# Layer 1's windowed attention: seven slots for each tile of queries instead of eight, with the score banks split four and two

**Profile.** One profiled execution on the slowest core, in us unless ns is written; L12 is line 12 of the kernel. 1 busy time (PEld: TensorE's weight loads), 2 busy tenths in 40 slices (PEclk: granted clock), 3 DMA queues, 4 the chain that ended last, 5 costly groups with the idle time before them and its releaser, 6 DMA issues. The chain is left out here.

```text
span 3330.2 us, 46679 instructions
## 1 busy us (share of the span) xinstructions
PE 3162.4 (95%) x15444; PEld 1835.6 (55%) x15445; DVE 1959.4 (59%) x4751; ACT 1568.6 (47%) x3527; POOL 710.9 (21%) x847
## 2 busy tenths in 40 slices
PE   8899998898999989999998999999999999999999
PEld 4455555555666663333334666665555666666555
DVE  6999996452111136666664878875322777776332
ACT  5666662221222225666665666664221655655221
POOL 1000002542000024555533322321001211211111
PEclk9999999899999999999999999999999999999999
DMA  9800004003111120111101000000001000000000
GB/s 332 286 1 1 1 1 154 31 29 108 46 46 44 46 83 23 29 29 29 29 13 40 10 8 10 10 7 31 0 0 34 8 10 11 8 8 5 14 13 26
DMA packets 114253, 134.09 MB, mean 40 GB/s; under 512 B 14478, under 2 KB 100342, under 8 KB 113786
## 3 DMA queue, kind: packets, MB, share of 16 engines
q1 hardware_dynamic: 106042, 109.54, 10.1%
q0 software_dynamic: 7872, 21.77, 2.1%
q10 hardware_dynamic: 128, 0.10, 0.0%
HBM read 60.30 MB, written 60.83 MB: 36 GB/s over the span
## 5 line engine op out<-in xcount | busy, mean ns | idle before, releaser
L1801 DVE CUSTOM_DVE_ANT_0 sb_win_masked<-ps_win_pss,sb_win_around 128x384 f32<-128x384 f32 (+1 forms) x512 | 256.4, 538 | 178.2 <-PE ps_win_pss L1929 175.9
L2438 PE MATMUL ps_loc_psa<-sb_stk_w,sb_loc_hT 128*128 128x512 f32 x768 | 351.4, 607 | 2.7 <-ACT sb_loc_hT L2194 2.7
L2227 ACT ACTIVATE sb_loc_pr<-ps_loc_psw,sb_loc_nb,sb_loc_sc 128x256 f32<-128x256 f32 x512 | 281.2, 568 | 119.0 <-DVE sb_loc_nb L2359 119.0
L1929 PE MATMUL ps_win_pss<-sb_win_kT,sb_win_q 32*128 32x384 f32 (+1 forms) x1024 | 230.8, 522 | 36.1 <-DVE sb_win_qtok L1801 34.2
L1663 ACT ACTIVATE sb_win_pT<-ps_win_pst 128x512 f32<-128x512 f32 x368 | 200.1, 595 | 125.6 <-PE ps_win_pst L1940 105.2
L2438 PEld LDWEIGHTS ps_loc_psa<-sb_stk_w,sb_loc_hT 128*128 128x128 f32 x768 | 142.3, 192 | 179.8 <-issue 179.8
L749 PE MATMUL ps_rec_psp<-sb_rec_hT,sb_rec_w 128*128 128x512 f32 x512 | 233.0, 599 | 0.8 <-DVE sb_keep_modf L504 0.8
L2675 ACT ACTIVATE sb_mlp_gl<-ps_mlp_ps,sb_stk_col 128x512 f32<-128x512 f32 x96 | 66.0, 687 | 331.1 <-PE ps_mlp_ps L2767 331.1
L2721 DVE SCALAR_TENSOR_TENSOR sb_mlp_hid<-ps_mlp_ps,sb_stk_col,sb_mlp_gl 128x512 f32<-128x512 f32 (+1 forms) x112 | 75.1, 673 | 243.0 <-ACT sb_mlp_gl L2675 242.7
L2140 POOL TENSOR_TENSOR sb_loc_t<-sb_loc_t 128x512 f32<-128x512 f32 x64 | 81.4, 1272 | 620.4 <-DVE sb_loc_t L2308 620.4
L1352 DVE TENSOR_TENSOR sb_exp_hid<-ps_exp_ps,sb_exp_act_f 128x512 f32<-128x512 f32 x71 | 49.1, 692 | 279.3 <-PE ps_exp_ps L1386 279.3
(11 more groups left out here) (355 smaller groups left out, 6668.3 us busy)
## 6 DMA issues: line engine op xcount, KB each, us to landing
sorted_tokens<-sb_rec_blank SPq DMA_DIRECT2D x9, 4224.0 KB, 30.4
sb_exp_rows<-sorted_tokens SPq DMA_DIRECT2D x71, 128.0 KB, 2.0
expert_results<-sb_exp_res SPq DMA_DIRECT2D x71, 128.0 KB, 1.7
sb_moe_w_in<-in_L_ffn_w_in_eDF SPq DMA_DIRECT2D x8, 512.0 KB, 10.7
sb_moe_w_sw<-in_L_ffn_w_swiglu_eDF SPq DMA_DIRECT2D x8, 512.0 KB, 10.8
sb_exp_w_out<-in_L_ffn_w_out_eFD POOLq DMA_DIRECT2D x8, 512.0 KB, 9.0
sb_stk_angles<-in_angles SPq DMA_DIRECT2D x32, 128.0 KB
sb_stk_xs_b<-sb_stk_y SPq DMA_DIRECT2D x64, 63.5 KB
```

Of the source, the lines that this page charges most:

```text
L1801: nc.vector.tensor_tensor_reduce(masked[:, pair % 2, j, 0:keys], pss[:, (n + j) % PLAIN, 0:keys], around[:, first:first + keys], 1.0, -3e3 ...
L1929: nc.tensor.matmul(pss[:, n % PLAIN, 0:len(keys) * P], q[rows, u % RINGS, g], kT[rows, keys[0]:keys[-1] + 1].rearrange("p a n -> p (a n)") ...
L2227: e = nc.scalar.activation(pr[:, hf, h], psw[:, hf, h // 2, h % 2 * 256:h % 2 * 256 + 256], ACT.Exp, scale=sc8[:, b, hh:hh + 1], bias=nb[: ...
L2438: t = nc.tensor.matmul(psa[:, c], hT[:, b, k, 1 - k:P + 1 - k], w[:, k, c * 512:(c + 1) * 512], start=(k == 0), stop=(k == KD - 1))
```

**Timings so far.**

| what | value |
|---|---|
| median time of three runs | 3323.56 us (3322.09 to 3326.98) |
| the profiled execution, its own time | 3331.93 us |
| its span | 3330.2 us |
| mean granted TensorE clock | 0.978 |
| PE busy / DVE / ACT / POOL | 95% / 59% / 47% / 21% |
| turned products (L1940), first and last start | 1257.0 and 1775.5 us |
| one step of a tile with three key tiles, slot 2 to slot 2 | 1555.20 to 1571.87 us, 16.67 us |
| starts of slots 2 to 7, 0, 1 in it | 1555.20, 1557.27, 1559.82, 1561.95, 1563.86, 1566.19, 1568.25, 1569.95 us |
| PE waiting for DVE in 1300 to 1760 us (L1929, PE's own row / weight loads' row) | 28.0 us, 81 times / 127.6 us, 203 times |

**Computes.**

```python
W = 2 * WIN + 1                       # WIN = 128
Q = (x @ Wq.T).reshape(B, S, HKV, G, HEAD_DIM)
K = (x @ Wk.T).reshape(B, S, HKV, HEAD_DIM)
V = (x @ Wv.T).reshape(B, S, HKV, HEAD_DIM)
...
scores = jnp.einsum('bskgd,bswkd->bskgw', Q, K_win) * scale
scores = jnp.where(valid[None, :, None, None, :], scores, jnp.float32(-jnp.inf))
attn = jax.nn.softmax(scores, axis=-1)
out = jnp.einsum('bskgw,bswkd->bskgd', attn, V_win)
out = out.reshape(B, S, HQ * HEAD_DIM)
return out @ Wo.T
```

**Change tried.** A step has seven slots. Slot 0 issues four plain products (pairs 0 and 1) and no turned one; slots 1 to 6 issue two plain and two turned products each. Plain scores get four banks, turned scores two. The second group's value product moves from slot 7 to slot 0 of the next step. The projection moves from slot 3 to slot 2, where the third group's value product is; the copies of its result go to slot 3. The other small products and copies move one slot forward. The filler matmuls (`spin`) of the first steps are five a slot instead of eight and leave out step 0.

```diff
--- before.py
+++ after.py
@@ -1434,7 +1434,7 @@
     RINGS = 3
     TOKENS = 4
     QKV = D + 2 * AKV * AHD
-    PLAIN, TURNED = 3, 3
+    PLAIN, TURNED = 4, 2
     PARTS = 12
     FIRST_ROWS = 3
     GOT = 4
@@ -1482,7 +1482,7 @@
         s_lst, s_lmv, s_lln, s_lrstd, s_lnmr, s_lxn, s_lym = (
             m.sem(f"lead_{n}") for n in "stats mv ln rstd nmr xn ymul".split())
         s_got = [keep["soft"].sem(f"win_got{n}") for n in range(GOT)]
-        SLOTS_PER_UNIT = AH // 2
+        SLOTS_PER_UNIT = AH // 2 - 1
 
         def lanes(u, queue):
 
@@ -1508,6 +1508,10 @@
         def groups_before(u):
 
             return sum(len(key_tiles(n)) for n in range(u))
+
+        def pairs_of(k):
+
+            return (0, 1) if k == 0 else (k + 1,)
 
         def in_order(n):
 
@@ -1703,30 +1707,30 @@
                             normalise(s + 2)
                         if k == 0 and 0 <= s - 1 < NT:
                             place_maxima(s - 1)
-                        if k == 1 and s + 2 < NT:
+                        if k == 2 and s + 2 < NT:
                             modulate(s + 2)
                         if k == 3 and 0 <= s - 2 < NT:
                             copy_output(s - 2)
                         if k == 3 and s - 2 == NT - 1:
                             act.wait_ge(s_logs, NT - 1)
                             move_last_sums()
-                        if k == 4 and s + 2 < NT:
+                        if k == 3 and s + 2 < NT:
                             copy_tokens(s + 2)
-                        if k == 6 and s + 2 < NT:
+                        if k == 5 and s + 2 < NT:
                             copy_queries(s + 2)
-                        if 0 <= s - 1 < NT and 0 <= k - 2 < 2 * len(key_tiles(s - 1)):
-                            exps(s - 1, k - 2)
+                        if 0 <= s - 1 < NT and 0 <= k - 1 < 2 * len(key_tiles(s - 1)):
+                            exps(s - 1, k - 1)
                         if k == 2 and s + 3 < NT:
                             deviation(s + 3)
                         if k == 6 and 0 <= s - 2 < NT:
                             log_sums(s - 2)
-                        if k == 7 and 0 <= s - 2 < NT:
+                        if k == 6 and 0 <= s - 2 < NT:
                             invert_sums(s - 2)
                         if k == 6 and s == NT:
                             lead_deviation()
                         if k == 2 and s == NT + 1:
                             lead_rows()
-                        if k == 7 and s == NT + 1:
+                        if k == 6 and s == NT + 1:
                             pack_last_output()
 
                 def lead_deviation():
@@ -1819,27 +1823,28 @@
 
                 def step(s):
                     for k in range(SLOTS_PER_UNIT):
-                        if k == 4 and s + 2 < NT:
+                        if k == 3 and s + 2 < NT:
                             copy_key_tokens(s + 2)
-                        if k == 7 and s + 2 < NT:
+                        if k == 4 and 0 <= s - 3 < NT:
+                            add_output(s - 3)
+                        if k == 6 and s + 2 < NT:
                             copy_keys(s + 2)
                         if k == 5 and s == -2:
                             combine(2)
                         if k == 6 and s < 0:
                             gate_output_weights(s + 2)
                         if 0 <= s < NT:
-                            maxima(s, k)
+                            for pair in pairs_of(k):
+                                maxima(s, pair)
                         if k == 0 and 0 <= s - 3 < NT:
                             divide(s - 3)
                         if k == 1 and s + 3 < NT:
                             statistics(s + 3)
                         if k == 3 and s + 3 < NT:
                             offsets(s + 3)
-                        if k == 4 and 0 <= s - 3 < NT:
-                            add_output(s - 3)
                         if k == 5 and s == NT:
                             lead_statistics()
-                        if k == 7 and s == NT:
+                        if k == 6 and s == NT:
                             lead_offsets()
 
                 def lead_statistics():
@@ -1984,38 +1989,43 @@
 
                 def step(s):
                     for k in range(SLOTS_PER_UNIT):
-                        turned = 0 <= s - 1 < NT and 0 <= k - 2 < 2 * len(key_tiles(s - 1))
-                        if s <= 0:
-                            spin(nc, ident, pst[:, TURNED - 1], 8)
-                        if s == NT + 1 and k > 5 or s == NT + 2 and k < 2:
+                        turned = 0 <= s - 1 < NT and 0 <= k - 1 < 2 * len(key_tiles(s - 1))
+                        if s < 0:
+                            spin(nc, ident, pst[:, TURNED - 1], 5)
+                        if s == NT + 1 and k > 4 or s == NT + 2 and k < 2:
                             spin(nc, ident, pss[:, 0], 10)
-                        if 0 <= s < NT:
-                            maxima_done(s, k)
+                        plain = pairs_of(k) if 0 <= s < NT else ()
+                        for pair in plain:
+                            maxima_done(s, pair)
                         if turned:
-                            exps_done(s - 1, k - 2)
+                            exps_done(s - 1, k - 1)
+                        if k == 0:
+                            for pair in plain:
+                                scores(s, pair, 0)
+                                scores(s, pair, 1)
                         for j in range(2):
-                            if 0 <= s < NT:
-                                scores(s, k, j)
+                            if k and plain:
+                                scores(s, plain[0], j)
                             if turned:
-                                scores_turned(s - 1, k - 2, j)
+                                scores_turned(s - 1, k - 1, j)
                         if k == 0 and 0 <= s - 1 < NT:
                             turn_maxima(s - 1)
+                        if k == 0 and 0 <= s - 2 < NT:
+                            values(s - 2, 1)
                         if k == 1 and s + 2 < NT:
                             turn_input(s + 2)
                         if k == 2 and 0 <= s - 2 < NT and len(key_tiles(s - 2)) == 3:
                             values(s - 2, 2)
-                        if k == 3 and s + 2 < NT:
+                        if k == 2 and s + 2 < NT:
                             project(s + 2)
-                        if k == 4 and 0 <= s - 3 < NT:
+                        if k == 3 and 0 <= s - 3 < NT:
                             project_out(s - 3)
+                        if k == 4 and s + 2 < NT:
+                            turn_queries(s + 2)
                         if k == 5 and s + 2 < NT:
-                            turn_queries(s + 2)
-                        if k == 6 and s + 2 < NT:
                             turn_keys(s + 2)
                         if k == 6 and 0 <= s - 1 < NT:
                             values(s - 1, 0)
-                        if k == 7 and 0 <= s - 1 < NT:
-                            values(s - 1, 1)
 
                 spin(nc, ident, pst[:, TURNED - 1], 36)
                 pe.wait_ge(s_w, 48)
```

**Forecast.** TensorE set the pace before; the change tightens its wait for ScalarE's exponentials. Longer full steps add 49 us, shorter first and last steps give back about 6 and issue pauses perhaps 4: 3363 us, range 3340 to 3382.

**Effect.** Slower: a run takes 1.4% more time than it did.

The changed kernel takes 3373.47 us (median of six runs, 3364.01 to 3376.84) against 3326.18 us (median of six, 3322.09 to 3330.15) for the kernel before: a ratio of 1.0139, with a 95% interval of 1.0125 to 1.0154. It is 47 us slower.

The account below looks back on a forecast made before the run.

Parts of the forecast that it names:

- The mechanism: Slots following turned products: with two turned banks, the next slot needs both exponentials of the slot before, not only the first.
- the full steps: Some 27 steps with three key tiles: each 1.8 us longer, together +49 us.
- The saving: Per step: one slot's pair of plain products removed, 0.85 us, and most of the waiting for VectorE.
- The least slot: Slots 1, 3, 4 and 5: 2.45 us each, though they hold 1.4 to 2.2 us of TensorE work.
- Slot 2, with the value product and the projection: Slot 2 of a step: 1.07 + 1.06 + 1.56 = 3.69 us.
- slot 0, with four plain products, the turned maxima and a value product: Slot 0 of a step: 0.85 + 0.66 + 1.06 = 2.57 us; it needs all four plain banks.
- Slot 6: Slot 6 of a step: lasts until VectorE's second maximum is out, 2.4 us.
- The step: A full step of seven slots: 18.46 us, 1.8 us more than 16.67.
- issue pauses that fall into waits: TensorE's issue pauses, now falling into waits: perhaps 4 us given back.
- The first and last steps: The shorter steps at both ends, with fewer filler products: give back about 6 us.
- The last steps: Shorter steps at the end: with the first ones, part of about 6 us given back.
- The other side: Exponentials' wait hidden, TensorE's 15.2 us sets the step: about 3280 us; chance of faster by over 0.2%: 0.09.

**Why the prediction was right.**

The forecast was 3363 us, slower, with 3340 to 3382 as its range; the measured time is 3373.47 us. The mechanism was the forecast one. That the total came so close is in part luck: the full steps were overrated by 8 us, and a tail that came out longer instead of shorter, with more time at the lower clock, filled that up and more. Below, the steady part is the 24 steps between the normalisations of the 7th and the 31st tile; the head is what lies ahead of it in this stage, the tail what lies behind it.

**The main cause.** With two turned banks instead of three, TensorE waits for both exponentials of a slot before it may write the next turned products. So a slot with turned products that another such slot follows can't be shorter than 2.39 us, and five of the seven slots of a step are of that kind. The wait eats more than the 0.68 us of TensorE's work that four plain products in one slot save. TensorE's waits grew from 1.01 to 3.20 us a step (2.73 us of it this wait), and a step from 16.67 to 18.18 us. With only half of each exponential computed and all else as it was, the least slot fell to 1.97 us, a step to 16.64 us and the kernel from 3373.5 to 3317.0 us; of these 56 us some 37 are the shorter steps, and most of what else its steady part gained is a granted clock of 1.00 there instead of 0.96. With half of each maximum left out instead, those slots kept their 2.39 us and the kernel took 3370.8 us. So this wait is for ScalarE, although the profile of the changed kernel writes it down to VectorE.

**How much is the split and how much the layout.** With the bank split alone, in the old eight slots, the kernel took 3343.7 us, 16 us more than before: slots with turned products grew to 2.39 us, and the two slots with plain products alone paid most of it back, from 1.70 and 1.91 to 1.43 and 1.21 us, since four plain banks end their wait. That makes a step of 16.84 us, 0.17 more than before. The rest of the 16 us is not this wait: in 15 steps the slot that holds the projection stretched by 0.45 us for a reason that stays open, and the tail was 8.6 us longer, with 23.8 us at the lower clock instead of 6.8.

The seven slots took the cheap slots away and put projection and third value product into one slot of 3.56 us, behind a slot 1 that waits 0.88 us. With that value product moved into slot 1 the kernel took 3346.4 us, 27 us less, and a step 17.25 instead of 18.18. So 0.93 of the 1.51 us by which a step grew go with where that work stands, beside a slot 1 that had 0.88 us to spare. Laid out so, seven slots are no better than eight with the same banks: the times 3346.4 and 3343.7 us lie in each other's ranges. What is left is mostly the wait: even with nothing but it in five slots, 2.39 us each, and slots 0 and 6 at their 2.44 and 2.61, a step is 17.00 us, more than the 16.67 of before. Seven slots with three turned banks weren't run.

**The steps of the forecast, one by one.**
- The saving was to be 0.85 us a step, and TensorE's own work to fall to about 15.2 us. It fell by 0.68 us, from 15.66 to 14.98. Four plain products in different row groups took no longer (0.93 us) than two (0.91). The Trainium skill, "TensorE: Matmul & The Clock Gate", section "Part 3: Packing small matmuls — row/col tiling", says that such products run at the same time; by those two rows the trace agrees.
- The least slot was forecast at 2.45 us, as the end of the second exponential at 2.25 us and 0.2 us to wake TensorE; it is 2.39, with 0.14 us to wake it. The mechanism, both exponentials instead of the first, is the one that the runs showed.
- Slot 2, with the value product and the projection, was forecast at 3.69 and took 3.56; slot 0, with four plain products, the turned maxima and a value product, at 2.57 and took 2.44. The groups of matmuls follow each other a little closer than the busy times of their rows: a value product of 1.06 us starts 1.00 us ahead of the group behind it.
- Slot 6 was forecast at 2.4, as the end of VectorE's second maximum, and took 2.61. It does depend on VectorE (2.21 with half of each maximum left out), but the start of slot 0 came 0.36 us after the last row of the maxima, more than the 0.14 us behind an exponential.
- The step: 18.46 forecast, 18.18 measured, so 41 us instead of 49 over 27 full steps. The forecast then took off perhaps 4 us for issue pauses that fall into waits; no run measures that term by itself, and what there is of it is in the 41.
- The forecast left out the granted clock. In the steady part it fell from 0.98 to 0.96. The 20 full steps there average 18.64 us (before: 17.00), 0.46 us above the undisturbed step where it had been 0.33. That is about 4 us over 27 steps, less than the fall of the clock suggests, since part of a slow stretch falls into a wait.
- The first and last steps together were to give back about 6 us. The first did: from the end of the stage before to the third tile's scores the changed kernel is 5.5 us shorter. The two steps that follow, longer like the others, leave 2.7 us of it.
- The last steps gave nothing back, and this is the term that was wrong by most: the tail is 15.3 us longer in the profiled execution. Its last four steps with plain products are 8.0 us longer, 1.8 to 2.2 us each. Behind the last plain product the tail takes 36.4 us instead of 29.1, with 26.6 us at the lower clock instead of 6.8. The run with half of each exponential takes 28.9 us there, with 7.1 at the lower clock, and the one with the split alone 33.5, with 20.2. So the last 7 us go with the clock; what makes it fall there was not isolated.

The terms so add up to 39 us in the steady part, 15 in the tail and 3 back in the head, with 4 us ahead of the stage that the change didn't cause. That is 8 us more than the medians differ by, since the profiled execution of the changed kernel is its slowest.

The other side, a step set by TensorE's own 15.2 us and a time near 3280, didn't come: even with half of each exponential left out the step was 16.64 us, with 1.74 us of waiting in it.

**What to carry to other kernels.**

When banks are moved from one ring to another, write down for each ring which read its next write waits for, and compute the least slot as write, read and wake-up in a row; with a ring of two and two writes a slot that is the whole read of the last slot (here 1.17 + 1.08 + 0.14 = 2.39 us). A slot's length is the larger of that and the work in it, so small work belongs in the slots that wait, and merging slots pays only if the merged ones weren't the cheap ones. Where two engines end in the same hundredth of a microsecond, as here, the releaser in a profile isn't evidence: read the waits in the code, or shorten one engine's work and see if the wait moves. And where the run that tests a cause also changes the granted clock, judge the cause by undisturbed steps and not by the kernel's time.

**What the runs showed of the hardware.**

The clock dipped more often in the changed kernel: TensorE's granted clock went to its lower level, 1.2 of 2.4 GHz, ten times between 1300 and 1760 us, 37.5 us in all, and four times, 13.7 us, in the kernel before. Each of these dips began around the end of the longest wait of its step: at most 0.2 us ahead of it or 0.7 us behind it. In the changed kernel that wait is the 0.99 us ahead of slot 6, in the kernel before the 0.63 us ahead of slot 2. From the timeline of the changed kernel, the first value product of slot 6 in such a dip, and that of an undisturbed slot 6:

```profile
1613.32 1.93 PE L1970 MATMUL ps_win_pso<-sb_win_pT,sb_win_v 128*32 128x512 f32 x8
...
1725.04 1.06 PE L1970 MATMUL ps_win_pso<-sb_win_pT,sb_win_v 128*32 128x512 f32 x8
```

That slot 6 took 3.53 us instead of 2.61. In the kernel before a dip cost more, since no wait behind slot 2 takes up a part of it: slot 2 took 3.71 us instead of 2.07, as the starts of slots 2 and 3 of such a step show:

```profile
1355.59 0.76 PE L1929 MATMUL ps_win_pss<-sb_win_kT,sb_win_q 32*128 32x384 f32 x1 [0.63 <-DVE sb_win_qtok L1801]
...
1359.30 0.58 PE L1929 MATMUL ps_win_pss<-sb_win_kT,sb_win_q 32*128 32x384 f32 x1
```

The Trainium skill, "TensorE: Matmul & The Clock Gate", section "A second HAM failure mode: psum-queue depth-cycling", says that frequent short idle times between groups of matmuls, as a kernel cycles through its PSUM banks, can make the clock gate swing between its two levels. The changed kernel, with 3.20 us of such waits a step against 1.01, agrees. The other runs don't let it stand as a rule of how much TensorE waits. These are windows of 402 us in their steady part, the clock third from last, first the bank split alone:

```profile
1302.00:1704.00 402.00, 368.30 (x2307) 132.55 (x2307) 249.80 (x949) 257.86 (x537) 214.57 (x320) 1.00 0.10 27
```

then the kernel with the third value product in slot 1:

```profile
1302.00:1704.00 402.00, 346.10 (x2286) 123.75 (x2284) 245.06 (x941) 255.38 (x534) 211.61 (x316) 1.00 0.10 27
```

The first waits 1.1 to 1.5 us in most steps, more than the kernel before with its 1.01, and has no dip there. The second waits 2.38 us a step and has one. The run with half of each maximum left out waits 2.73 us a step and has seven in its 24 steady steps. So moving one value product out of the full slot took away nearly all dips of the steady part; it didn't in the tail, where that kernel was at the lower clock for 27.8 us of 103.0. Nor is it uneven slots as such that bring them: the split alone has slots from 1.21 to 3.01 us and no dip in this part. What brings the dips stays open.

The head of the stage, where the filler products stand, differs too. The kernel before and the one with the split alone, with eight fillers a slot and fillers in step 0, were at the lower clock for 10.3 and 10.1 us of the head. The four kernels with seven slots, five fillers a slot and none in step 0, were there for 23.9 to 27.3 us. From about the first plain products to the steady part, first the kernel before, then the changed one:

```profile
1238.00:1302.00 64.00, 57.81 (x373) 25.57 (x371) 37.06 (x153) 31.28 (x67) 22.18 (x34) 1.00 0.07 18
1238.00:1303.00 65.00, 52.79 (x295) 19.74 (x296) 35.32 (x148) 31.17 (x67) 23.92 (x37) 0.87 0.07 20
```

The head was shorter all the same. No run changed the fillers alone, so that they hold the clock up here is likely and not shown.
